# Unread TensorE products of ones ahead of the first work and at fourteen waits of a fused decoder block

### Which function is being tuned?

```python
x = x + jnp.tanh(g_xattn[0]) * _L0_xattn_ref(ctx_1024, ctx_1024, _layernorm(x), ...)   # 16 heads of 8, softmax across the heads of one token
x = x + jnp.tanh(g_ffn[0])   * _L0_ffn_ref(_layernorm(x), W, Wp, bp, sim, temp, Wd0, Wu0, ...)  # linear layer + one of 4 low-rank experts
x = x + jnp.tanh(g_xattn[1]) * _L1_xattn_ref(_layernorm(x), ctx_1024, mask, ...)       # 8 heads of 64, softmax over 128 keys
x = x + jnp.tanh(g_ffn[1])   * _L1_ffn_ref(_layernorm(x), Wr, br, W1, b1, W2, b2)      # 8 experts, top 2, 20 places per expert
```

### Which lines change?

`busy(n, bank)` issues n products of `ones_rows` with itself, 128 by 128 in bf16, into the first 128 columns of a PSUM bank. Nothing reads them, and they signal nothing. Thirty-six stand ahead of the first step, behind a wait for `ones_rows`. At 14 places in the order of TensorE, 218 more stand directly ahead of the wait of a piece for its input: the table gives the piece, the index of its sample, the number of products and the bank.

```diff
+BUSY_FIRST = 36
+BUSY = {
+    ("lnT", 1): (12, 1), ("su_proj", 0): (24, 2), ("lnT", 2): (36, 1), ("o0T", 0): (16, 3), ("lnT", 3): (28, 1),
+    ("o0T", 1): (20, 6), ("lnT", 4): (16, 1), ("pT0", 0): (8, 0), ("pT1", 0): (6, 0), ("pT1", 1): (8, 0),
+    ("pT1", 2): (10, 0), ("pT1", 3): (8, 0), ("pT1", 4): (8, 0), ("pT1", 5): (8, 0),
+}
...
+            def busy(n, bank):
+                for _ in range(n):
+                    mm(bank[:, 0:P], ones_rows[:, :], ones_rows[:, :], start=True, stop=True)
+
+            def keep_busy(piece, k):
+                n, bank = BUSY.get((piece, k), (0, 0))
+                busy(n, banks[bank])
...
                 if live(t, "lnT"):
                     k = t - LAG["lnT"]
+                    keep_busy("lnT", k)
                     pe.wait_ge(S["xn_a"], signalled("xn_a", k))
...
+            pe.wait_ge(rows_cleared, 4)
+            busy(BUSY_FIRST, PB["ln"])
             for t in range(STEPS):
                 step(t)
```

More of the change, by code:

```diff
@@ L1116, in step @@
                     k = t - LAG["pT1"]
+                    keep_busy("pT1", k)
                     pe.wait_ge(S["pn1"], signalled("pn1", k))
@@ L1145, in step @@
                 if live(t, "su_proj"):
+                    keep_busy("su_proj", 0)
                     pe.wait_ge(S["su_sim"], signalled("su_sim", 0))
@@ L1390, in step @@
                     k = t - LAG["o0T"]
+                    keep_busy("o0T", k)
                     pe.wait_ge(S["o0n"], signalled("o0n", k))
@@ L1659, in step @@
                     k = t - LATE["pT0"]
+                    keep_busy("pT0", k)
                     pe.wait_ge(S["pn0"], signalled("pn0", k))
```

### What does the profiler show before the change?

One profiled execution on the slowest core, in us unless ns is written; L12 is line 12 of the kernel. 1 busy time (PEld: TensorE's weight loads), 2 busy tenths in 40 slices (PEclk: granted clock), 3 DMA queues, 4 the chain that ended last, 5 costly groups with the idle time before them and its releaser, 6 DMA issues.

```text
span 512.8 us, 11754 instructions
## 1 busy us (share of the span) xinstructions
PE 458.8 (89%) x3750; PEld 380.2 (74%) x3750; DVE 432.0 (84%) x1370; ACT 405.2 (79%) x1482; POOL 351.2 (68%) x447
## 2 busy tenths in 40 slices
PE   2546887898998889999999999999999989999996
PEld 1335666666666767888888888888888867888996
DVE  5998898999999999999999999999999986552323
ACT  2233887888888889999999999999999888866452
POOL 5356887888888888888888888888888851121000
PEclk9995998999999999999999999999999999999999
DMA  7400010000011100111110111111131001125562
GB/s 203 110 1 3 5 42 7 6 6 7 7 47 47 49 7 2 47 48 47 47 53 8 48 48 47 48 48 47 47 89 43 2 1 53 53 62 169 178 167 62
DMA packets 37356, 25.79 MB, mean 50 GB/s; under 512 B 3600, under 2 KB 32944, under 8 KB 37168
## 3 DMA queue, kind: packets, MB, share of 16 engines
q1 hardware_dynamic: 36432, 23.19, 15.9%
q10 hardware_dynamic: 864, 1.87, 1.1%
HBM read 22.95 MB, written 2.10 MB: 49 GB/s over the span
## 4 chain that ended last, share of the span: by engine, by line
PE 55%; DVE 17%; ACT 15%; POOL 6%; issue 4%; DMA 1%; SPq 0%; DVEq 0%
PE psum L1352 5%; PE psum L1225 5%; PE psum L1260 4%; PE psum L1442 4%; POOL rstd L542 3%; PE psum L1242 2%; PE psum L1305 2%; ACT pT L999 2%; ACT pT L1024 2%; PE psum L1409 2%; PE psum L1304 2%; PE psum L1574 2%; DVE mv L2118 2%; ACT xn L965 2%; ACT p L871 1%
## 5 line engine op out<-in xcount | busy, mean ns | idle before, releaser
L485 POOL TENSOR_TENSOR prod_qk<-qkv 128x1024 f32<-128x1024 f32 x24 | 49.8, 2073 | 14.9 <-ACT qkv L787 14.9
L644 POOL TENSOR_TENSOR prod_qk<-qkv 128x1024 f32<-128x1024 f32 x24 | 50.0, 2081 | 0.0
L871 ACT ACTIVATE p<-psum,nmx 128x128 f32<-128x128 f32 x112 | 39.6, 365 | 5.9 <-DVE nmx L1993 4.4
L881 ACT ACTIVATE p<-psum,nmx 128x128 f32<-128x128 f32 x112 | 40.4, 399 | 0.0
L1768 DVE TENSOR_REDUCE psum<-prod_qk 128x128 f32<-128x1024 f32 x28 | 34.1, 1218 | 0.0
L515 POOL TENSOR_TENSOR prod_av<-e,qkv 128x512 f32<-128x512 f32 x28 | 31.0, 1108 | 1.7 <-ACT e L816 1.7
L542 POOL TENSOR_TENSOR rstd<-var,minus_half 128x4 f32<-128x4 f32 (+1 forms) x30 | 30.2, 1005 | 2.4
L1352 PEld LDWEIGHTS psum<-kT,qT 64*128 64x128 f32 x384 | 23.3, 187 | 9.1 <-ACT qT L748 9.1
L1993 DVE TENSOR_REDUCE nmx<-psum 128x8 f32<-128x1024 f32 x24 | 29.3, 1223 | 0.5
L1802 DVE TENSOR_REDUCE o<-prod_av 128x64 f32<-128x1024 f32 x24 | 29.0, 1209 | 0.7 <-POOL prod_av L572 0.7
L1902 DVE TENSOR_REDUCE psum<-prod_qk 128x128 f32<-128x1024 f32 x24 | 29.3, 1219 | 0.1
(11 more groups left out here) (456 smaller groups left out, 1772.5 us busy)
## 6 DMA issues: line engine op xcount, KB each, us to landing
w1s<-in_W SPq DMA_DIRECT2D x32, 256.0 KB, 2.8
w2s<-in_W SPq DMA_DIRECT2D x32, 256.0 KB, 3.2
ctx_ring<-in_ctxT SPq DMA_DIRECT2D x32, 64.0 KB, 1.8
out<-o_out SPq DMA_DIRECT2D x16, 128.0 KB, 1.8
x_all<-in_x SPq DMA_DIRECT2D x4, 448.0 KB, 4.5
pack_b<-in_pack_b ACTq DMA_DIRECT2D x1, 1025.0 KB, 6.7
pack_a<-in_pack_a ACTq DMA_DIRECT2D x1, 279.5 KB, 3.0
bufT<-in_biases ACTq DMA_DIRECT2D x1, 192.0 KB, 3.9
```

What stands on the lines that cost most here:

```text
L485: nc.gpsimd.tensor_tensor(pqk, qv, kv, ALU.mult).then_inc(S["qkb"], 1)
L644: nc.gpsimd.tensor_tensor(pqk, qv, kv, ALU.mult).then_inc(S["qka"], 1)
L871: last = nc.scalar.activation(p1[:, 0, c, :], PB["s1_0"][:, c * P:(c + 1) * P], ACT.Exp, bias=nmx1[:, k % 2, 0 + c:1 + c], accum_out=sm1[: ...
L881: last = nc.scalar.activation(p1[:, 1, c, :], PB["s1_1"][:, c * P:(c + 1) * P], ACT.Exp, bias=nmx1[:, k % 2, 4 + c:5 + c], accum_out=sm1[: ...
```

### What were the times without the change?

| | before |
|---|---|
| median of 3 runs | 516.11 us (515.3 to 517.82) |
| the profiled execution: its time, its span | 516.22 us, 512.8 us |
| mean granted TensorE clock | 0.983 |
| busy: PE, PEld | 458.8 us (89%), 380.2 us (74%) |
| busy: DVE, ACT, POOL | 432.0 us (84%), 405.2 us (79%), 351.2 us (68%) |
| start of the first matmul | 6.07 us |
| largest shares of the chain that ended last | PE 55%, DVE 17%, ACT 15%, POOL 6% |

### What was predicted before the run?

The first samples were taken as one serial pass through the engines, VectorE capping the gain. Gains of 1.9, 1.2 and 0.7 us made 3.8 us, net of fillers about 3.6, so 512.5 us, range 509.5 to 516.3 us.

### What happened to the run time?

Run time went down by 0.57%.

| | before | after |
|---|---|---|
| median of 19 runs each | 516.36 us (513.65 to 520.94) | 514.08 us (511.59 to 515.66) |
| ratio, 95% interval | | 0.9943 (0.9924 to 0.9962) |
| the profiled execution: its time, its span | 516.22, 512.8 us | 514.11, 512.3 us |
| mean granted TensorE clock | 0.983 | 0.982 |
| busy: PE, DVE | 458.8, 432.0 us | 469.0, 432.0 us |

A forecast was written before the change was run, and what follows sets the result against it.

The forecast's parts named there:

- The likeliest outcome named: Whole kernel: faster by over 0.5%, chance 0.62, against 0.29 for within 0.5% and 0.09 for slower.
- both low stretches: First samples, 38 to 52 us and near 85 us: clock granted in full, TensorE's steps shrinking about 2.6 and 1.6 us.
- VectorE caps the gain: From 38 to 52 us: only VectorE's waits before the scores' maximum are recoverable, about 1.9 us of 2.6 us.
- The second stretch: Near 85 us: VectorE's waits of 1.07 us plus 0.2 us recoverable, about 1.2 us.
- What the fillers take: 36 early products take 4.0 us inside the first wait; two later groups may cost 0.3 us, mostly off the chain.
- the first stretch: From 38 to 52 us: clock granted in full, about 1.9 us gained from VectorE's waits.
- the early part: Before 33 us: faster matmuls add about 0.7 us at the one place where VectorE waits for them.
- the step with the largest term in the sum: From 38 to 52 us: full clock through the first fall, gaining about 1.9 us.

### Why was the prediction right, and where it was not?

The main cause of the gain is the one that was named: the unread products keep the array at work in the waits of the first samples, so TensorE's clock is granted in full over stretches where its steps are on the chain. It is shown by products of the same number at the same places with 8 columns in place of 128: they left the clock low from 28 to 51 us and did not shorten the kernel (ratio 1.0012, 0.9994 to 1.003), where the change brought 0.9943 (0.9924 to 0.9962). The forecast was 512.5 us with a range of 509.5 to 516.3 us; measured were 514.08 us. The gain forecast was 3.6 us, the one measured 2.9 us by the ratio, or 2.56 us by the distance between two milestones of TensorE, its third group of products with `xn` at 20 us and its third group with `o1T` at 90 us: 72.34 us before and 69.78 us after. By this distance the products with 8 columns were worth 0.67 us, a quarter of what those with 128 columns brought, so their ratio alone makes the contrast look larger than it is. The likeliest outcome named, faster by over 0.5%, is what the median ratio shows (0.57%), but its interval of 0.38 to 0.76% lies on both sides of that line.

- That the clock would be granted in full through both low stretches, that of 38 to 52 us and that near 85 us, failed for the first. Before, it was low from about 38 to 52 us, after, from about 39.5 to 50 us. The group of 20 products ahead of it ended at 35.15 us, and a wait of 2.26 us was left. The gain forecast there was 1.9 us; from the fourth group of products with `xn` to the first group with `o1T` 0.62 us was measured (33.28 to 32.66 us). This is the largest miss of the sum. With the two groups on either side grown from 20 and 16 to 54 and 30 products, the low stretch shrank to about 4 us and the same distance to 30.93 us, and the kernel took 510.44 us, ratio 0.9909. So the gain that the prediction wanted from this stretch was there to be had, and the groups as sized did not deliver it.
- The prediction held that VectorE caps the gain there at its own waits, 1.9 us of the 2.6 us by which TensorE's steps shrink. The cap is real but was sized too low: with the low stretch almost gone, 2.35 us were gained (33.28 to 30.93 us). Of VectorE's waits of 0.20, 0.76, 0.82 and 0.26 us between 46 and 53 us only the first was left, at 0.19 us, and VectorE needed 2.40 us less for the same work though the three others come to 1.84 us. Where no wait stands, its next instruction starts about 0.1 us ahead of the end of the one before it, so a printed wait understates what is recoverable.
- The second stretch, near 85 to 89 us: 1.2 us forecast, 1.60 us measured (27.57 to 25.97 us, from the first to the third group with `o1T`). Put in alone, the 56 products at `pT0` and `pT1` gave the same 25.96 us and a ratio of 0.9962 (0.9943 to 0.9981). The forecast took only VectorE's waits of 1.07 us and 0.2 us as recoverable. But from 85.6 us to the group with `o1T` the chain runs through TensorE alone, and the 1.6 us by which its steps shrink there came back in full: the eight products with `xnT` and `pack_b` advance it by 1.42 us before and by 0.98 us after.
- Early, the forecast was 0.7 us where VectorE waits near 27 us for the first output of `o0T`; measured were 0.34 us (11.49 to 11.15 us). VectorE's wait there was 0.25 us in the trace of the kernel before, so the low figure could have been read off. That VectorE paces everything else ahead of 38 us held: without the 108 of the 244 products that stand ahead of 24 us the distance of the milestones was 69.58 us, ratio 0.9952 (0.9931 to 0.9973), and a kernel with larger groups, whose clock stayed at 1.00 from 20 to 25 us, was no earlier at the fourth group of products with `xn` (11.16 us behind the third, as against 11.15 us).
- What the fillers take: 4.0 us were forecast for the 36 early ones and 3.86 us measured, 107 ns each, just inside the first wait. The 0.3 us that two later groups might cost, mostly off the chain, is not to be seen.

The Trainium skill's page "TensorE: Matmul & The Clock Gate", section "What's actually happening", says of the clock that "the default state is throttled, and activity releases the throttle". The traces agree: the eight products with `ctx_ring` near 31 us take 1.92 us before and 1.06 us with the added products in the waits, and the same 244 instructions with 8 columns leave them at 1.92 us.

The misses cancel in part only: the first stretch fell short by 1.3 us and the early part by 0.4 us, while the second stretch and the unseen cost of the fillers gave about 0.6 us back. That the time still came out close to the forecast owes something to luck: the step with the largest term in the sum did not happen as described.

One difference between the two profiled executions lies outside the changed part. Their spans differ by 0.5 us only, although the store near 428 us is issued 2.2 us earlier after the change. From there to the store for the last samples the distance was 65.82 us before and 67.51 us after. In the eight profiled kernels it ranged from 64.93 to 67.68 us: about 65.0 us in three with no load of expert weights (`w2s`) on the chain there, 65.8 to 66.8 us in three with one of 3.05 to 5.08 us, and 67.5 and 67.7 us in two with two of 4.85 to 5.12 us each. Why a load is slow in one execution was not tried. One execution of each kernel can't tell chance from a cause in the kernel; the two kernels with two such loads are the changed one and the one with 8 columns.

### What carries over to other kernels?

Where the first samples pass through the engines one by one and TensorE is on their chain, a matmul's time in that part may be twice its time in the steady state; compare the same line in both before counting on either. Unread products in the waits buy that back, but only next to stretches where TensorE is on the chain: here 108 of 244 did nothing that could be measured, and two groups grown by 48 products in all were worth 1.49 us, as much as the 36 early products and the 152 at `lnT`, `su_proj` and `o0T` together (1.45 us). Size such a group by the wait that it leaves over (2.26 us here, 0.36 us with the group grown) and look at the clock behind it. To size the gain, read which engine the chain runs through in each stretch; printed waits of another engine gave too low a figure in both.

### What did the runs show of the hardware?

- The granted clock of the profile is not to be trusted ahead of its first fall. Before the change it reads 1.00 from 16 to 36 us, yet the eight products with `ctx_ring` take as long as at a clock of 0.50, and the same products of the changed kernel, in a stretch whose clock reads 0.50, take the same 1.92 us. Before:

```profile
20.14 1.92 PE L1656 MATMUL psum<-ctx_ring,pack_b 128*128 128x128 f32 x8
31.84 1.92 PE L1656 MATMUL psum<-ctx_ring,pack_b 128*128 128x128 f32 x8
```

  after:

```profile
20.01 1.92 PE L1680 MATMUL psum<-ctx_ring,pack_b 128*128 128x128 f32 x8
31.16 1.06 PE L1680 MATMUL psum<-ctx_ring,pack_b 128*128 128x128 f32 x8
```

  So the mean clocks, 0.983 before and 0.982 after, can't be compared. The Trainium skill's page "TensorE: Matmul & The Clock Gate", in its note on trace caveats under "Seeing it yourself", warns against full trust in single records of the gate and advises a cross-check; this trace agrees, and the durations of a repeated matmul gave that check.
- A short low stretch moves with small changes ahead of it: near 85 to 89 us before, at 70 to 75 us in one execution each with the products at `pT0` and `pT1` taken out and in the kernel whose added products have 8 columns. It cost 1.2 to 1.6 us wherever it fell (27.17, 27.35 and 27.57 us against 25.97 us). Each of the five profiled kernels with 128-column products at `pT0` and `pT1` is free of it, and each of the three without them has it.
